# Start of a fused two-layer block on 8 cores: clearing before the first layer norm, warm-up products regrouped, first rows split over two load queues, later loads held back

**Trace summary.** How to read it: one execution, slowest core, us unless ns; L and a number is a source line. 1 busy time by engine, 2 the same in 40 slices (tenths; PEclk the granted TensorE clock), 3 DMA queues, 4 the chain that set the end, 5 groups by cost and what they waited for, 6 DMA issues and landing times.

```text
span 140.5 us, 4270 instructions; the slowest of 8 cores (137.1 to 140.5 us)
## 1 busy us (share of the span) xinstructions
PE 123.6 (88%) x1222; PEld 99.7 (71%) x1222; DVE 111.4 (79%) x254; ACT 100.9 (72%) x285; POOL 42.9 (31%) x53
## 2 busy tenths in 40 slices
PE   5446999999999999999999999899798877599981
PEld 5436989789978995889988769666665644384650
DVE  0068389999699899938999699989899998918373
ACT  2114489999999987799999997201999867576830
POOL 2064374103001300002011996660105783300040
PEclk9999999999999999999999999999999999959999
DMA  1978992000000000000000000000000000000002
GB/s 48 142 281 330 190 339 101 2 0 5 0 5 2 0 0 7 0 5 2 0 0 5 5 0 5 2 5 0 0 0 7 0 0 0 5 2 0 5 2 75
DMA packets 3190, 5.53 MB, mean 39 GB/s; under 512 B 352, under 2 KB 1504, under 8 KB 3168
## 3 DMA queue, kind: packets, MB, share of 16 engines
q1 hardware_dynamic: 2736, 4.20, 10.3%
q10 hardware_dynamic: 432, 1.07, 2.8%
HBM read 5.00 MB, written 0.26 MB: 37 GB/s over the span
## 4 chain that ended last, share of the span: by engine, by line
PE 73%; DVE 9%; issue 7%; DMA 4%; ACT 4%; DVEq 1%; POOL 1%; ACTq 0%; POOLq 0%
PE psum L525 10%; PE psum L547 10%; PE psum L514 9%; PE psum L475 6%; PE psum L600 5%; PE psum L476 5%; PE psum L477 5%; DMA x_rows<-y 4%; PE psum L690 3%; PE psum L576 3%; PE psum L677 2%; ACT probs_t L866 2%; DVE max_wide L1092 2%; PE psum L700 2%; DVE xn L1063 2%
## 5 line engine op out<-in xcount | busy, mean ns | idle before, releaser
L860 ACT ACTIVATE probs<-psum,neg_max 128x256 f32<-128x256 f32 x64 | 30.1, 507 | 2.2 <-DVE neg_max L1084 1.9
L866 ACT ACTIVATE probs_t<-psum 128x512 f32<-128x512 f32 x32 | 16.9, 609 | 14.8 <-PE psum L677 14.8
L1084 DVE TENSOR_REDUCE neg_max<-psum 128x2 f32<-128x512 f32 x32 | 20.8, 682 | 2.9 <-PE psum L514 2.8
L1092 DVE TENSOR_REDUCE max_wide<-psum 128x2 f32<-128x512 f32 x32 | 20.3, 680 | 0.1
L409 POOL TENSOR_TENSOR inv_wide<-row_inv,ones 128x256 f32<-128x256 f32 x8 | 5.0, 624 | 39.7 <-DVE row_inv L1098 35.9
L525 PE MATMUL psum<-ident,probs 128*128 128x128 f32 x128 | 16.9, 274 | 0.0
L860 ACT ACTIVATION_READ_ACCUMULATOR probs<-psum,neg_max 128x1 f32 x64 | 15.3, 239 | 0.0
L525 PEld LDWEIGHTS psum<-ident,probs 128*128 128x128 f32 x128 | 14.3, 141 | 1.4 <-issue 0.6
L547 PE MATMUL psum<-probs_t,v_rows 128*32 128x256 f32 x256 | 14.6, 380 | 0.4 <-DVE probs_t L968 0.4
L797 ACT ACTIVATE probs_t<-psum 128x512 f32<-128x512 f32 x22 | 12.8, 630 | 0.7 <-PE psum L525 0.6
L547 PEld LDWEIGHTS psum<-probs_t,v_rows 128*32 128x32 f32 x256 | 8.3, 110 | 5.4 <-issue 0.7
(11 more groups left out here) (206 smaller groups left out, 324.8 us busy)
## 6 DMA issues: line engine op xcount, KB each, us to landing
qk_rest_sb<-qk_rest SPq DMA_DIRECT2D x2, 256.0 KB, 9.0
wv_raw<-wv ACTq DMA_DIRECT2D x1, 512.0 KB, 8.3
wo_t<-wo SPq DMA_DIRECT2D x1, 512.0 KB, 10.8
wqk_xt<-wqk_t SPq DMA_DIRECT2D x1, 512.0 KB, 13.4
wqk_x<-wqk_rows SPq DMA_DIRECT2D x1, 512.0 KB, 14.1
qk_first_sb<-qk_first ACTq DMA_DIRECT2D x1, 274.0 KB, 6.3
x_rows<-y SPq DMA_DIRECT2D x2, 128.0 KB, 7.7
qk_rest_sb<-qk_rest ACTq DMA_DIRECT2D x1, 256.0 KB, 9.9
```

The source lines that it names most:

```text
L860: last = act.activation(probs[:, h % RP, t, :], src[:, t * TOKENS:(t + 1) * TOKENS], ACT.Exp, bias=neg_max[:, h, t:t + 1], accum_out=row_s ...
L866: act.activation(to, src, ACT.Exp).then_inc(own, 1)
L1084: dve.tensor_reduce(neg_max[:, h, :], src.rearrange("p (t k) -> p t k", t=TILES), AX.X, ALU.max, negate=True).then_inc(own, 1)
L1092: dve.tensor_reduce(max_wide[:, seq_of(i), u // 2, :, at], src.rearrange("p (t k) -> p t k", t=TILES), AX.X, ALU.max, negate=True).then_in ...
```

**Timings so far.**

| what | before |
|---|---|
| median time of 3 runs | 141.86 us (141.55 to 153.41) |
| profiled execution, its own time | 142.06 us |
| its span (slowest core, core 2) | 140.5 us; the cores lie between 137.1 and 140.5 us |
| busy share PE, DVE, ACT, POOL | 88%, 79%, 72%, 31% |
| PE busy from 12 to 26 us | 14.0 of 14 us |
| PE busy from 120 to 125 us, granted clock | 3.59 of 5 us, 0.81 |
| `xn` instruction (line 1063), 8 of them | median 341 ns, longest 2609 ns |
| bytes loaded, mean rate over 3.4 to 22 us | 5.0 MB, mostly 100 to 400 GB/s |
| `warm` product, 128 columns of float32, line 484 | two records of 421 ns each; 16 records from 1.48 to 5.23 us |
| `wproj` load (line 340): issued at, to landing | 8.37 us, 13.3 us later |
| rows after `*` (line 743) | 16 records, from 108.8 us on, median 275 ns |

**Reference program.**

```python
# layer 0
xn = layernorm(x)
q, k, v = heads(xn @ Wq.T + bq), heads(xn @ Wk.T + bk), heads(xn @ Wv.T + bv)   # 16 heads of 64
s = merge(softmax(q @ k.T / 8) @ v) @ Wo.T + bo
x = x + s * silu(relu(xn @ w1 + b1) @ w2 + b2)
# layer 1: projections with sign(W) * mean|W|, feed-forward with W rounded to -1, 0, 1 by mean|W|
xn = layernorm(x)
s = binlinear(merge(attention(binlinear(xn, Wq), binlinear(xn, Wk), binlinear(xn, Wv))), Wp)  # 16 heads of 8
h = layernorm(gelu(xn @ ternary(W_fc).T)) * ln_w + ln_b
x = x + s * silu(h @ ternary(W_proj).T)
```

**Patch.**

1. In GpSimd's list `zero0` comes before `rstd0`.
2. The warm-up products were 8, then 3 after `stat0`, then `x0`, then 4. They are now 10, then 6 after `stat0`, then `x0`, then 4.
3. The rows of the first sequence (128 KB) were one load, first on SyncE's queue. They are now two loads of 64 partitions, first on SyncE's and first on ScalarE's queue.
4. SyncE waits for `wsl0` (VectorE's first low part of weights) before it issues the last 11 loads of its list, from `w2` on, together about 3.1 MB.
5. The unread products of layer 1 were 3, 2 and 3 (before `ss3_1`, `sx2_2`, `sx3_0`). They are now 4, 3, 3, 4 and 1 (before `ss3_1`, `sx2_2`, `sx3_1`, `sx3_0`, `at3_1`), written `*count.bank`, and wait only for the last use of the bank they write.

```diff
-warm0@ ... warm10@ x0@0 warm11@ warm12@ warm13@ warm14@
+warm0@ ... warm15@ x0@0 warm16@ warm17@ warm18@ warm19@
-... ss3_1@1736*3 ... sx2_2@4073*2 ... sx3_1@3260 ... sx3_0@6740*3 ... at3_1@0
+... ss3_1@1736*4.1 ... sx2_2@4073*3.4 ... sx3_1@3260*1.3 ... sx3_0@6740*4.6 ... at3_1@0*1.0
@@ POOL_ORDER
-rstd0 zero0 bvc0 wvl0 ...
+zero0 rstd0 bvc0 wvl0 ...
-LATER_WARM = {8: "stat0"}
+LATER_WARM = {10: "stat0"}
@@ SyncE
-            sp.dma_start(x_rows[:, 0:1], y[:, 0:1]).then_inc(loaded["y0"], 16)
+            sp.dma_start(x_rows[0:P // 2, 0:1], y[0:P // 2, 0:1]).then_inc(loaded["y0"], 16)
             sp.dma_start(qk_rest_sb[:, 0], qk_rest[0]).then_inc(loaded["qkw1"], 16)
             sp.dma_start(x_rows[:, 1:SEQS], y[:, 1:SEQS]).then_inc(loaded["y1"], 16)
             sp.dma_start(w1_raw[:, :], w1).then_inc(loaded["w1"], 16)
             sp.dma_start(qk_rest_sb[:, 2], qk_rest[2]).then_inc(loaded["qkw3"], 16)
+            sp.wait_ge(*done("wsl0"))
             sp.dma_start(w2_sb[:, :, :], w2).then_inc(loaded["w2"], 16)
@@ TensorE
                 if name in fills_of:
-                    to = room(name)[0]
-                    for _ in range(fills_of[name]):
-                        pe.matmul(to[:, 0:P], ident[:, :], ident[:, :], start=True, stop=True)
+                    count, b = fills_of[name]
+                    before = [use for use in bank_uses[b] if tensor_names.index(use[0]) < tensor_names.index(name)]
+                    wait_for(pe, emptied_by(*before[-1]))
+                    for _ in range(count):
+                        pe.matmul(psum[:, b, 0:P], ident[:, :], ident[:, :], start=True, stop=True)
@@ ScalarE
+            act.dma_start(x_rows[P // 2:P, 0:1], y[P // 2:P, 0:1]).then_inc(loaded["y0"], 16)
             act.dma_start(qk_first_sb[:, :], qk_first).then_inc(loaded["qkw0"], 16)
@@ VectorE, stat
-                        dve.wait_ge(loaded[f"y{i}"], 16)
+                        dve.wait_ge(loaded[f"y{i}"], 32 if i == 0 else 16)
```

More of the change, by code:

```diff
@@ L30 @@
 TENSOR_ORDER = """
[L31 to L40, removed]
@@ L41 @@
-ss3_3@1457 sx3_1@3260 pw2_2@4 ss3_2@1253 sx3_0@6740*3 ht3_0@5 ab2_0@2 ht3_1@3 sh3_1@4 pw3_1@1 sx3_3@2764 pw3_0@0
-sx3_2@5143 ab2_1@2 z3@0 at2@6 pw3_3@7 pw3_2@3 ab3_0@2 gx3@1 ab3_1@5 y2@4 at3_1@0 at3_0@7 ut2@3 y3_1@6 y3_0@1
+warm0@ warm1@ warm2@ warm3@ warm4@ warm5@ warm6@ warm7@ warm8@ warm9@ warm10@ warm11@ warm12@ warm13@ warm14@ warm15@
+x0@0 warm16@ warm17@ warm18@ warm19@ qk0_0@1 qk0_1@2 qk0_2@3 qk0_3@4 v0_0@5 v0_1@6 sc0_0@70 sc0_2@21 sc0_1@35 f0_1@6
+f0_0@7 qk0_4@4 pt0@0 qk0_6@3 pt1@7 pt2@2 pt3@5 pt4@0 sc0_3@76 sc0_4@24 x1@5 qk0_5@1 z0@0 qk0_7@3 cut0@5 v0_3@7 qk1_1@0
@@ new lines @@
+v0_2@4 pt6@1 r0_0@5 pt5@2 pt7@3 sc0_5@64 sc0_6@57 sc0_7@21 pv0_0@3 pv0_1@4 pt8@6 pt9@3 pt13@7 r0_1@5 pt12@0 qk1_2@6
+qk1_0@3 v1_2@1 qk1_3@5 r0_3@7 pt10@2 pt15@0 pt14@1 r0_2@3 pt11@4 sc1_2@26 sc1_0@17 sc1_1@34 pv0_3@0 pv0_2@1 sc1_3@52
+pt16@0 qk1_5@4 o0_0@3 qk1_4@7 o0_1@ pt17@1 pt18@5 pt20@0 ut0@4 pt21@6 sc1_4@37 sc1_5@21 r1_1@4 pt19@5 qk1_7@0 f1_1@6
+v1_3@4 f1_0@3 x2@1 qk1_6@5 v1_0@2 k2_1@6 h2_1@1 h2_0@7 q2_1@0 v1_1@3 q2_0@5 k2_0@4 r1_0@6 pt24@7 pt22@2 pt23@5 pt25@6
+sc1_6@43 sc1_7@02 pv1_0@5 pv1_1@1 ss2_1@0756 z1@2 pt26@4 r1_2@1 pt27@3 pt30@7 pt29@2 pt31@6 pt28@5 r1_3@1 ss2_0@3472
@@ new lines @@
+pv1_2@6 pv1_3@1 o1_0@5 sh2_0@3 ss2_3@4760 o1_1@ sx2_1@1234 ut1@7 sx2_0@6504 w2@7 ap0@2 ht2_1@3 ss2_2@5672 ht2_0@0 x3@1
+pw2_1@5 k3_0@4 h3_0@2 q3_0@1 q3_1@6 h3_1@7 sh2_1@4 pw2_0@2 k3_1@5 ss3_1@1736*4.1 sx2_3@2450 z2@3 ss3_0@6251
+sx2_2@4073*3.4 pw2_3@2 w3@6 sh3_0@0 ss3_3@1457 sx3_1@3260*1.3 pw2_2@4 ss3_2@1253 sx3_0@6740*4.6 ht3_0@5 ab2_0@2
+ht3_1@3 sh3_1@4 pw3_1@1 sx3_3@2764 pw3_0@0 sx3_2@5143 ab2_1@2 z3@0 at2@6 pw3_3@7 pw3_2@3 ab3_0@2 gx3@1 ab3_1@5 y2@4
+at3_1@0*1.0 at3_0@7 ut2@3 y3_1@6 y3_0@1
@@ L67 @@
 POOL_ORDER = """
-rstd0 zero0 bvc0 wvl0 wll0 rstd1 wsl3 wsl2 wd0_0 wvl1 wd0_1 wd0_3 wd0_2 wd1_1 rstd2 wd1_0 tp2_1 tp2_0 st2_1 st2_0
+zero0 rstd0 bvc0 wvl0 wll0 rstd1 wsl3 wsl2 wd0_0 wvl1 wd0_1 wd0_3 wd0_2 wd1_1 rstd2 wd1_0 tp2_1 tp2_0 st2_1 st2_0
 wd1_2 tp2_3 st2_3 tp2_2 hr2 wd1_3 hw2_1 lnb0 hw2_0 st2_2 rstd3 st3_1 st3_0 tp3_2 tp3_3 hr3 st3_3 st3_2 hw3_1 hw3_0 gb3
@@ L143, in gated_blocks @@
     banks_of = {n: [int(b) for b in banks.partition("*")[0]] for n, _, banks in (w.partition("@") for w in TENSOR_ORDER)}
-    fills_of = {w.partition("@")[0]: int(w.partition("*")[2]) for w in TENSOR_ORDER if "*" in w}
+    fills_of = {w.partition("@")[0]: [int(n) for n in w.partition("*")[2].split(".")] for w in TENSOR_ORDER if "*" in w}
     for i in ITEMS0:
```

**After the run.** New time over old: 0.962, so faster.

The changed kernel took 136.09 and 136.56 us. The ratio to the kernel before (141.81 us median) is 0.962, with a 95% interval of 0.957 to 0.967: 5.4 us faster. Executions in which cores ran at a granted clock near 0.83 (two of the four of this kernel, 147.5 and 147.7 us) are not counted in this document, and where few others remain, the spans of those cores are compared that kept a clock above 0.93, in whichever execution (counted cores).

A forecast was written before the change was run, and what follows sets the result against it. It took the kernel as bound by how soon TensorE gets its first real operands and at which clock, alternating with VectorE near the end: 141.9 - 2.2 - 1.0 - 0.4 = 138.3 us, between 136.9 and 140.4.

The forecast's parts named there:

- The unread products of layer 1, counted with 0.4 us: On the chain with 0.90 us; waiting for one bank only, part falls into the wait; more products listed, so 0.4 us.
- The first projection 2.2 us earlier: At the start: normalising 2.1 us less, rows 0.4 us; transpose near 9.6, not 11.86 us, so 2.2 of 2.5 us remain.
- The rows 0.4 us earlier: At the start: first rows as the head of both queues have less traffic around them, worth 0.4 us.
- The clock's rise, 1.0 us of gain: TensorE, busy from about 7.1 us, rises to 2.4 GHz near 12.5 us; some 10 projections save 0.1 us each.
- Nothing for the held loads: Held loads, issued from about 10 us, have landed by about 22 us, first reader after 24 us; nothing counted.
- The other side of the forecast, 144 us by such stalls: Held loads miss their readers, ScalarE stalls around 22 us, extra products delay the transpose: 144 us; slower by over 2%: 0.04.

**Why the prediction missed the time.**

The forecast was 138.3 us between 136.9 and 140.4; the kernel took 136.1 and 136.6 us, on the forecast's side but below its range. The measured 5.4 us has two causes: the first projection starts earlier (3.5 us on the slowest core; with the parts of the start put back the kernel took 2.0 us more), and the end stretch of layer 1 keeps TensorE's clock and waits less (2.7 us; with its unread products put back 3.1 us more). The second was mis-sized, and that carried the time out of the range. The start came out near its forecast by luck: 2.2 us for the earlier projection and 1.0 for the clock make 3.2, and the first scores came 3.5 us earlier with 3.5 and nothing.

- *The unread products of layer 1, counted with 0.4 us.* This is the step that failed. It was taken from the 0.90 us that these products held on the chain of waits, as if they were only work to be moved off it; what they do to the clock was put at nothing. Between the steps `sx2_3` and `z3` of layer 1 the slowest core went from 19.35 to 16.69 us, 2.7 us. With the old products put back alone the kernel took 139.39 us, 3.1 more (one execution). Its profile shows both parts: a core that kept its clock needed 17.70 us, which is 1.24 more than with products that wait for one bank; a core whose clock fell to 0.76 and 0.90 needed 19.28, another 1.58. With the old number alone put back, each product still waiting for one bank, two cores kept the clock and needed 16.4 us, and two lost it and needed 19.0 and 20.3. The table before had the sign in it: a granted clock of 0.81 from 120 to 125 us. At 0.81 and 0.85 over ten microseconds, (0.19 + 0.15) x 5 = 1.7 us of full clock were missing there. The products ahead of `sx3_0` even take longer on the chain now, 1.13 us against 0.90, and that is cheap beside the clock.
- *The first projection 2.2 us earlier.* It came 3.5 us earlier on the slowest core. Normalising did shrink as forecast, from 2.68 to 0.60 us, once the clearing ran ahead: it takes 2.67 or 2.68 us on all eight cores of each kernel with the clearing behind `rstd0`, and 0.60 or 0.61 on all eight with it ahead. The Trainium skill has a mechanism for it in "SBUF — State Buffer", section "SBUF: two separate sides": the port pair that GpSimd shares with VectorE's 2-port modes is "an **exclusive lock**, not a bandwidth split", so that the one that comes second is blocked. The traces agree that the two do not share: the first of the two normalising instructions starts 0.16 us behind the first clearing and takes 2.61 us, to the end of the second; in which mode it ran, no run here shows.
- *The rows 0.4 us earlier.* They came 2.5 us earlier on the slowest core. That did not add up with the rest: the six warm-ups after the statistics did not hold the transpose, which started at 7.24 instead of the forecast 9.6 us, but then the first weights, whose copy starts at 8.24 us, held the projection until 10.42. With the rows as one load again and the clearing first the kernel took 135.5 and 136.9 us, so the halves bring nothing that these runs can measure beside the clearing order; with both undone it took 138.3 us. With the clearing order alone put back there is no time to compare, but the first projections came 0.6 us later on the mean, and the mean span of a core is 133.7 us (four cores) against 133.0, and 134.6 with both undone. So the two parts stand in for each other: the clearing order alone brings all of the start's gain that these runs can measure, the halves alone perhaps 1.0 of 1.6 us. The Trainium skill says in "DMA: Bandwidth & Descriptors", section "Issuing engines are not separate DMA queues", that loads of ScalarE and SyncE run on the same 16 DMA engines and interleave. The traces fit this: as two loads at the head of both queues the rows were ready at 3.6 to 4.3 us instead of 4.2 to 7.6, and the first weights, second on ScalarE's queue, at 7.4 to 8.2 us instead of 4.5 to 8.0.
- *The clock's rise, 1.0 us of gain.* None on the slowest core: first projection to first scores is 5.92 us before and after. The rise was forecast near 12.5 us, after one microsecond of projections at the lower level; it came at 4.4 us, during the warm-ups. Then TensorE idled from 8.5 to 10.4 us for the weights, and its clock fell at 11.2 us and was back at 14.7. On six other cores, which kept the clock, the two lie 4.4 us apart. With the old warm-ups put back alone the kernel took 135.43 us (one execution), and six of eight cores kept the clock, so their number is not what decides this.
- *Nothing for the held loads.* Right as to stalls: `wproj`, issued at 14.76 us, landed 7.8 us later, at 22.6 us, and its reader runs at 24.42 us; no engine of the slowest core waits for a load between 13 and 40 us, though the last of the held loads landed at 24.2 us, not by 22. The other side of the forecast, 144 us by such stalls, did not come. Without the wait the kernel took 134.95 and 135.00 us, so that it brings nothing.

What stays open: undoing the clearing order and the halves costs 2.0 us and the unread products 3.1, while everything together was worth 5.4; the remaining 0.3 is within the spread. In the mean span of a core it is not so near: 1.6 and 2.2 of 5.5 us, so that 1.7 us belongs to neither part alone. One difference that fits is that all eight cores of the kernel before lost their clock at the end, and only two of four with the old products alone; this was not tested. Why of four cores with the same instructions two lose their clock was not shown.

**What to carry to other kernels.**

Where a granted clock below 1.00 stands in the windows of a stretch, price the clock first: (1 - clock) x window is what it costs at most (1.6 us of at most 1.7 in one trace here, 3.8 of at most 6.8 in another). That figure does not show a clock that has not risen yet: at the start of the kernel before it was 1.00 on the slowest core while the products ran at half speed, so there look at the time between products. Unread products placed where the engine waits, on a bank that is already free, are judged by whether that row returns to 1.00 on all cores, not by their own time on the chain. Clearing and other GpSimd work belongs into the wait for the first data. An input that lands earlier moves the wait to the next input: look at what its companions do on every core before counting the whole of it.

**What the runs showed of the hardware beyond expectation.**

- The same load, first in the same queue, lands at very different times by core: with one load the statistics of the first rows start between 4.2 and 7.6 us, while two loads of half the size, at the head of two queues, bring them to 3.6 to 4.3 us on all eight cores of the changed kernel and to 3.6 to 4.6 in the others with two loads.
- A clock that falls in a stretch of short pauses can stay low for long. With the old number of unread products core 4 ran at 0.65, 0.50 and 0.50 for 15 us, though its own rows show it busy for 14.6 of them; in the ten microseconds before the fall it had paused three times, for 0.30, 0.69 and 0.57 us. Core 5 of the same run, with the same list and the same pauses to 0.01 us, kept 1.00, and so did core 7. The loss is 2.6 to 3.8 us of this stretch, and it falls on some cores only, of which the slowest sets the time.
